# Storing each bfloat16 part once, pairing key batches in the halves of the PE array, and normalising rows on ScalarE

## The diff under test

Each of the six parts (three for queries, three for keys) is stored once, with one DMA per batch, and the repetition is made when `attend` loads: six pieces per half of the partitions, each piece for both units of a batch, so 14 loads per batch instead of 10, and three batches are loaded ahead at the start instead of five units. The keys take batches in pairs: their 64 latent channels occupy the two halves of the PE array's rows (or columns, for the turn). Rows are normalised by ScalarE as scale x row + bias in queries, keys and cosine. The bias of the attention's output is added to the residual in `attend` instead of in `project`, by GpSimd in both.

```diff
-        COPIES = (Q_COPIES + ((5, 1, 2, False),) if queries else ...
-        STORES = len(COPIES) + has_v
+        FIRST_PART = 3 if keys else 0
+        STORES = 1 + has_v
...
-                for row, count, part, repeated in COPIES:
...
-                    sp.dma_start(dst, some).then_inc(stored[u], 16)
+                dst = m.qk_dram[bass.ds(b, 1), FIRST_PART:FIRST_PART + 3 * NQ, :, :, :, :]\
+                    .rearrange("o r d x p t -> (o d x p) r t")
+                sp.dma_start(dst, parts[:, u, :, :]).then_inc(stored[u], 16)
...
+            if act_norm:
+                nc.vector.scalar_tensor_tensor(out=drop[:, :], in0=stat[:, :, 0], scalar=-1.0, in1=rstd[:, :],
+                                               op0=ALU.mult, op1=ALU.mult).then_inc(drop_made, 1)
...
             def step(j, u):
-                run(normalize, j, u, 2)
+                if plain:
+                    run(normalize, j, u, 2)
...
+            def turn_pair(j, u):
+                b = j * RING + u
+                pe.wait_ge(normed, b * TT + 2 * TT)
+                if past(b - 2):
+                    pe.wait_ge(x_ready, b - 2)
+                for t in range(TT):
+                    for h in range(2):
+                        i = nc.tensor.matmul(turn[u // 2][W * h:W * h + W, t * P:(t + 1) * P], xn[:, u + h, t, :],
+                                             m.ident[:, :], start=True, stop=True)
+                i.then_inc(turned, 2)
...
+            def product_pair(j, u):
+                b = j * RING + u
+                pe.wait_ge(x_ready, b + 2)
+                if past(b):
+                    pe.wait_ge(multiplied, b * 2)
+                for wx, out in ((wq, pq), (wq2, pq2)):
+                    for h in range(2):
+                        i = nc.tensor.matmul(out[h][:, 0:T], wx[W * h:W * h + W, :], xT[u + h], start=True, stop=True)
+                i.then_inc(q_ready, 2)
+                if past(b):
+                    pe.wait_ge(v_taken, b)
+                for t in range(TT):
+                    for h in range(2):
+                        i = nc.tensor.matmul(pv[h][:, t * D:(t + 1) * D], xT[u + h][:, t * P:(t + 1) * P],
+                                             wv[W * h:W * h + W, :], start=True, stop=True)
+                i.then_inc(v_ready, 2)
...
+            def take_pair(j, u):
...
+                nc.scalar.activation(x_turned[:, u // 2, :], turn[u // 2][:, 0:T], ACT.Identity, scale=gain[:, :],
+                                     bias=shift[:, :]).then_inc(x_ready, 2)
...
+            def normalize_rows(j, u):
...
+                    if queries:
+                        nc.scalar.activation(xn[:, u % XN, t, :], row_of(src, n), ACT.Identity, scale=rr[:, one],
+                                             bias=drop2[:, one]).then_inc(normed, 1)
+                        nc.scalar.activation(row_of(m.y, n), row_of(src, n), ACT.Identity, scale=rstd[:, one],
+                                             bias=drop[:, one])
+                    else:
+                        nc.scalar.activation(xn[:, u % XN, t, :], row_of(src, n), ACT.Identity, scale=rstd[:, one],
+                                             bias=drop[:, one]).then_inc(normed, 1)
...
+        PIECES = ((qst, 0, 0, 3), (qst, 0, 3, 2), (qst, 0, 5, 1), (kst, 3, 0, 3), (kst, 4, 3, 2), (kst, 5, 5, 1))
+        STACK_DMAS, MROW_DMAS = 2 * len(PIECES) + 2, 2
...
+            def load(j, k, x):
+
+                b, g = j * BATCHES + k // 2, k // 2
+                for st, part, row, count in PIECES:
+                    src = m.qk_dram[bass.ds(b, 1), part:part + count, :, x, :, :].rearrange("o r d p t -> (o r d) (p t)")
+                    r0 = HALF * x + row * HD
+                    sp.dma_start(st[r0:r0 + count * HD, k:k + 2, :, :].rearrange("c k p t -> c (k p t)"), src)\
+                        .then_inc(stack_in[g], 16)
...
-            for k in range(LEAD):
-                load(0, k)
+            for k in range(0, 6, 2):
+                load(0, k, 0)
+                load(0, k, 1)
             bring_max(0, 0)
...
-                if has_unit(j, k, LEAD):
-                    if past(s - 2):
-                        sp.wait_ge(pv_done, s * 2 - 4)
-                    load(j + (k + LEAD) // RING, (k + LEAD) % RING)
+                if k % 2 and has_unit(j, k, 5):
+                    if past(s - 1):
+                        sp.wait_ge(pv_done, s * 2 - 2)
+                    load(j + (k + 5) // RING, (k + 5) % RING, 0)
+                if k % 2 == 0 and past(s) and has_unit(j, k, 4):
+                    load(j + (k + 4) // RING, (k + 4) % RING, 1)
...
-                    pe.wait_ge(stack_in[k], (j + 1) * (STACK_DMAS * 16))
+                    pe.wait_ge(stack_in[k // 2], (j + 1) * (STACK_DMAS * 16))
```

More of the change, by code:

```diff
@@ L165, in project @@
         src, stat, rstd = (m.lat, m.lat_stat, m.lat_rstd) if keys else (m.x, m.x_stat, m.x_rstd)
-        xn = sb("xn", [P, 2, TT, W])
+        XN = 4 if keys else 2
+        xn = sb("xn", [P, XN, TT, W])
         qk = sb("qk", [P, RING, NQ, T])
@@ L171, in project @@
         else:
-            x_turned = sb("xT", [W, 2, T])
-            xT = [x_turned[:, u % 2, :] for u in range(RING)]
+            x_turned = sb("xT", [P, 2, T])
+            xT = [x_turned[W * (u % 2):W * (u % 2) + W, u // 2, :] if keys else x_turned[:, u % 2, :] for u in range(RING)]
         rest = sb("rest", [P, 2, NQ, T])
-        parts = sb("parts", [P, RING, NQ, 3, T], bf16)
+        parts = sb("parts", [P, RING, 3 * NQ, T], bf16)
         if has_v:
@@ L178, in project, with row_of, part @@
             v_ready, v_taken = sem("v_ready"), sem("v_taken")
+        act_norm = not plain
+        if act_norm:
+            drop, drop_made = sb("drop", [P, NT]), sem("drop_made")
+        def row_of(a, n):
+            return a[:, bass.ds(n, 1), :].rearrange("p o d -> p (o d)")
+        def part(u, i):
+            if keys:
+                return parts[:, u, 2 - i:3 - i, :]
+            return parts[:, u, i:6 - i:5 - 2 * i, :] if NQ == 2 else parts[:, u, i:i + 1, :]
         turn = [ps(f"turn{u}", [P, 512]) for u in range(2)]
@@ L187, in project @@
         stored = [sem(f"stored{u}") for u in range(RING)]
[L191 to L194, removed]
-        STORES = len(COPIES) + has_v
+        FIRST_PART = 3 if keys else 0
+        STORES = 1 + has_v
         ordered = sem("ordered")
         if plain or rope:
-            wq = sb("wq", [W, D])
+            wq = sb("wq", [P, D])
         if plain or keys:
-            wv = sb("wv", [W, D])
-            pv = ps("pv", [P, 512])
+            wv = sb("wv", [P, D])
+            pv = [ps(f"pv{u}", [P, 512]) for u in range(2 if keys else 1)]
         if plain:
@@ L220, in project @@
             pq, pq2 = [ps(f"pq{u}", [P, 512]) for u in range(2)], [ps(f"pqr{u}", [P, 512]) for u in range(2)]
-            wq2 = sb("wq2", [W, D])
-            gain = sb("gain", [W, 1])
+            wq2 = sb("wq2", [P, D])
+            gain = sb("gain", [P, 1])
             cos_t, sin_t = sb("cos", [P, T]), sb("sin", [P, T])
@@ L227, in project @@
         if queries:
-            rr = sb("rr", [P, NT])
+            rr, drop2 = sb("rr", [P, NT]), sb("drop2", [P, NT])
             wd = sb("wd", [P, LAT])
@@ L234, in project @@
         if keys:
-            shift = sb("shift", [W, 1])
-            loads += [(wq[:, :], w["wkT"]), (wq2[:, :], w["wkrT"]), (wv[:, :], w["wvT0"]),
-                      (gain[:, :], w["lg"]), (shift[:, :], w["lb"])]
+            shift = sb("shift", [P, 1])
+            for r in (slice(0, W), slice(W, P)):
+                loads += [(wq[r, :], w["wkT"]), (wq2[r, :], w["wkrT"]), (wv[r, :], w["wvT0"]),
+                          (gain[r, :], w["lg"]), (shift[r, :], w["lb"])]
         N_LOADS = len(loads)
@@ L269, in store @@
                 sp.wait_ge(low, b + 1)
-                all_parts = parts[:, u, :, :, :].rearrange("p n k t -> p (n k) t")
-                for row, count, part, repeated in COPIES:
[L272 to L275, removed]
-                    sp.dma_start(dst, some).then_inc(stored[u], 16)
+                dst = m.qk_dram[bass.ds(b, 1), FIRST_PART:FIRST_PART + 3 * NQ, :, :, :, :]\
+                    .rearrange("o r d x p t -> (o d x p) r t")
+                sp.dma_start(dst, parts[:, u, :, :]).then_inc(stored[u], 16)
             steps(sp, lambda j, u: run(store, j, u, -LAG))
@@ L294, in rotated @@
                 nc.gpsimd.tensor_tensor(qk[:, u, 0, :], a1[:, u % 2, :], a2[:, u % 2, :], ALU.add).then_inc(qk_ready, 1)
[L296 to L301, removed]
             def lowest(j, u):
@@ L305, in lowest @@
                 pool.wait_ge(middle, b + 1)
-                nc.gpsimd.tensor_tensor(parts[:, u, :, 2, :], rest[:, u % 2, :, :], parts[:, u, :, 1, :],
+                nc.gpsimd.tensor_tensor(part(u, 2), rest[:, u % 2, :, :], part(u, 1),
                                         ALU.subtract).then_inc(low, 1)
@@ L311, in step @@
                     run(rotated, j, u, 0)
```

(119 more changed lines are left out.)

## The program it belongs to

```python
# layer 0: "plain" projection and attention
xw = einsum('bhtd,hde->bhte', x_h, w_att_val)        # x_h: the heads of layernorm(x)
att = softmax(einsum('bhte,bhse->bhts', xw, x_h) / sqrt(d))
o = einsum('bhts,bhsd->bhtd', att, vx) ... @ out_w.T + out_b
# layer 0, feed-forward block: "queries", "keys", "causal" attention, then 4 experts
q = rope(rmsnorm(layernorm(x)) @ Wq.T)
latent = layernorm(rmsnorm(layernorm(x)) @ Wdkv.T, ln_g, ln_b)     # 64 channels
k, v = rope(latent @ Wuk.T), latent @ Wuv.T
out = softmax(where(causal, q @ k.T / sqrt(8), -inf)) @ v ...
# layer 1: "cosine" projection and attention, then 8 experts with capacity
qkv = layernorm(x) @ Wqkv
q, k = rms_norm(q, q_scale), rms_norm(k, k_scale)
out = softmax(q @ k.T * scale) @ v ... @ Wproj + bproj
```

## Where the time went without the edit

| what | us |
|---|---|
| median of 3 runs | 2403.57 (2401.45 to 2403.6) |
| the profiled execution | 2402.34 |
| its span | 2400.5 |
| PE, DVE, ScalarE, GpSimd busy | 1779.3, 1604.3, 1335.4, 791.3 |
| high parts of 32 batches, first to last start: plain | 30.6 to 134.7 |
| the same: queries | 567.1 to 660.3 |
| the same: keys | 681.5 to 801.2 |
| the same: cosine | 1548.8 to 1691.5 |

### Its profile

The page is one execution under the profiler, slowest core; times in us unless marked ns, Lnnn a source line. Parts: engine busy times, 40 slices in busy tenths (PEclk is TensorE's granted clock), DMA queues, the critical chain, the costliest instruction groups (busy, mean ns, idle before and its releaser), DMA issues. The chain is left out here.

```text
span 2400.5 us, 58412 instructions
## 1 busy us (share of the span) xinstructions
PE 1779.3 (74%) x18220; PEld 1165.8 (49%) x18220; DVE 1604.3 (67%) x3058; ACT 1335.4 (56%) x2447; POOL 791.3 (33%) x1492
## 2 busy tenths in 40 slices
PE   4749999995579688888854299366599999851897
PEld 2424444443457455555534288233244444451786
DVE  7549999987946477777743033599699999753232
ACT  3538888883323376777621044277588888820343
POOL 5510000002423355555536354233100000046354
PEclk9559999998955599999965599678799999955999
DMA  6863333322434422222202466466422222132441
GB/s 187 265 179 112 104 112 101 112 83 78 132 103 138 127 79 79 76 78 79 65 27 86 143 218 217 110 193 200 142 83 80 79 81 80 43 122 77 134 122 53
DMA packets 350459, 274.98 MB, mean 115 GB/s; under 512 B 86707, under 2 KB 299599, under 8 KB 350336
## 3 DMA queue, kind: packets, MB, share of 16 engines
q1 hardware_dynamic: 339008, 248.40, 34.7%
q0 software_dynamic: 11328, 25.04, 3.0%
HBM read 142.03 MB, written 132.47 MB: 114 GB/s over the span
## 5 line engine op out<-in xcount | busy, mean ns | idle before, releaser
L976 DVE TENSOR_REDUCE plain_neg<-plain_max 128x4 f32<-128x1024 f32 x512 | 607.6, 1220 | 86.2 <-PE plain_max L766 83.8
L1085 ACT ACTIVATE plain_prob<-plain_exp 128x1024 f32<-128x1024 f32 x512 | 510.2, 1023 | 51.4 <-PE plain_exp L855 45.4
L976 DVE TENSOR_REDUCE causal_neg<-causal_max 128x6 f32<-128x768 f32 x256 | 238.9, 955 | 92.5 <-PE causal_max L773 91.2
L868 PE MATMUL plain_exp<-plain_prob,plain_vst 128*9 128x256 f32 x4096 | 271.4, 383 | 31.0 <-ACT plain_prob L1085 30.9
L1046 POOL TENSOR_TENSOR plain_msp<-plain_neg,plain_nil 128x16 bf16<-128x16 f32 x128 | 28.2, 220 | 706.3 <-DVE plain_neg L976 706.3
L766 PE MATMUL plain_max<-kept_kst,kept_qst 48*128 48x256 bf16 x2048 | 193.1, 278 | 87.9 <-DVE plain_neg L976 49.2
L1085 ACT ACTIVATE causal_prob<-causal_exp 128x768 f32<-128x768 f32 x256 | 197.0, 809 | 68.6 <-PE causal_exp L855 66.5
L855 PE MATMUL plain_exp<-kept_qst,kept_kst 50*128 50x256 bf16 x2048 | 200.5, 274 | 1.7 <-ACT plain_prob L1085 0.5
L1055 POOL TENSOR_SCALAR_AFFINE_SELECT causal_prob<-causal_prob 128x512 f32<-128x512 f32 x256 | 162.4, 634 | 0.0
L868 PEld LDWEIGHTS plain_exp<-plain_prob,plain_vst 128*9 128x9 f32 x4096 | 87.0, 90 | 145.6 <-ACT plain_prob L1085 64.7
L766 PEld LDWEIGHTS plain_max<-kept_kst,kept_qst 48*128 48x128 bf16 x2048 | 77.6, 95 | 146.1 <-DVE plain_neg L976 75.6
(11 more groups left out here) (306 smaller groups left out, 3895.8 us busy)
## 6 DMA issues: line engine op xcount, KB each, us to landing
kept_qst<-qk_stacks SPq DMA_DIRECT2D x384, 96.0 KB, 2.4
kept_kst<-qk_stacks SPq DMA_DIRECT2D x384, 96.0 KB, 2.3
e_wx<-w_experts SPq DMA_DIRECT2D x35, 514.5 KB, 4.1
slots<-plain_empty SPq DMA_DIRECT2D x16, 645.0 KB, 3.3
e_tok<-slots SPq DMA_DIRECT2D x40, 258.0 KB, 2.8
plain_vst<-v_rows SPq DMA_DIRECT2D x128, 72.0 KB, 2.4
e_tok<-places SPq DMA_DIRECT2D x35, 258.0 KB, 2.9
qk_stacks<-plain_parts SPq DMA_DIRECT2D x64, 128.0 KB
```

The costliest lines, as they stand in the source:

```text
L868: i = nc.tensor.matmul(place[32 * g:32 * g + VW, q0:T], vst[:, k, kt, h, :], prob[:, h // 2, h % 2, T * kt:T * kt + T - q0], start=kt == 0 ...
L976: nc.vector.tensor_reduce(neg[:, k % 2, :, :, p].rearrange("p t x -> p x t"), scores, AX.X, ALU.max, negate=True).then_inc(s_read, 1)
L1085: nc.scalar.activation(prob[:, p, :, 0:SW], exp_ring[EXP_AT[p]][:, :, 0:SW], ACT.Exp, scale=SCALE)\
```

## Forecast, written ahead of the run

Expected limits: PE in plain, ScalarE in queries, PE waiting for DVE in keys; ScalarE at about 4.1 us a batch in cosine. 2403.6 - 20 - 12 - 45 - 14 + 27 - 5 (store tails), about 2335 us, range 2295 to 2378.

## On the chip

Run time went up by 2.7%.

The changed kernel takes 2466.45 us (median of 3 runs, 2465.51 to 2469.0) against 2403.57 before: a ratio of 1.0267, with a 95% interval of 1.0244 to 1.0290. It is slower by 63 us, where 2335 us were forecast. The profiled execution has a span of 2463.8 us, against 2400.5.

What follows compares the result with a forecast made beforehand.

Steps and rivals of the forecast that it cites:

- Queries, 12 us back: Query projection: four DVE operations per batch move to ScalarE, which then limits at about 2.6 us a batch against 3.0.
- Keys, 45 us back: Key projection: pairing halves PE's 3.9 us per batch; with PE waiting for DVE over score banks, 4.9 us per pair.
- Cosine, 14 us back: Cosine projection: two normalisations of 922 ns each leave DVE; ScalarE's work becomes about 4.1 us a batch, against 4.65.
- Plain, 20 us back: Plain projection: bytes per batch fall from 0.93 to 0.54 MB; PE then limits, 2.9 us a batch against 3.5.
- The attention stages, 27 us lost: Start of three attention stages: 42 loads queue instead of 25, delaying first exponentials some 9 us each time.
- The strongest way to end slower: Keys: float32 halves do not overlap, a pair takes 10 us instead of 7.8; about 2450 us in all; slower 0.06.

## Afterwards

### Why the prediction was wrong

The main cause of the measured outcome: the normalisation was put last in ScalarE's step, behind the split of the middle parts, which waits for DVE's subtraction, which stands behind work that needs PE's products, while PE has the turn of the next normalised batch ahead of its products. This ring made a step of the queries 5.7 us long (176.1 us for 31 steps) instead of 3.0, which costs 83 us, and it withheld most of what the keys and the cosine projection could gain. With the normalisation moved to the beginning of ScalarE's step and nothing else changed, the kernel took 2324.5 us instead of 2466.5; with four buffers instead of two in the queries alone, 2387.4; with the rows back on DVE and the rest of the change kept, 2337.6. So with the ring open, ScalarE in place of DVE is worth 13 us of the whole kernel, and most of what the change can give comes from its other parts. The 2324.5 us also lie near the forecast of 2335, in part by luck: against its terms the queries then gave 9 us too little and the cosine projection 5 us more.

The Trainium skill says, in "TensorE: Matmul & The Clock Gate", section "Architectural detail: the array is 16× 32×32, not 1× 128×128", that the queues of ScalarE and VectorE are strictly first in, first out. The trace agrees: in each step ScalarE idles 3.1 us ahead of the middle split, with the rows of the next batch, which need nothing from DVE, standing behind it.

Point by point:

- **Queries, 12 us back: 83 us lost.** The step that failed is "ScalarE ... will become the limit at about 2.6 us a batch". It added up ScalarE's operations, took their place in its queue for harmless, and put ScalarE's waits at nothing. The sum itself held: with four buffers ScalarE was busy 54.6 of 60 us in steps of 2.86 us, which is 2.6 us a batch (four activations of 478 ns, which start 385 ns apart, are 1.5 us of it). The rest of such a step, 0.25 us, was its wait for DVE's subtraction (5.3 us in those 60). So even with the ring open the move to ScalarE gives the queries 3 to 5 us (88.6 and 90.0 us for 31 steps, 93.2 before), not 12.
- **Keys, 45 us back: 8 us.** That two batches run in the halves of the array for the price of one was right: eight matmuls of a pair's turn took 1.12 us, where four of one batch took 1.11 us before. But the same ring stood here: PE waited 3.4 to 4.0 us for the normalised rows in each pair, and a pair took 7.6 us on average, from turn to turn, instead of the forecast 4.9. With the rows on DVE again the keys gave back 43.4 us against the kernel before. With the normalisation first in ScalarE's step they gave back 45.6, and a pair took 5.1 us; PE still waited 1.4 to 2.7 us a pair there for the normalised rows, so the wait for DVE over the score banks, which the forecast gave as the limit, isn't what that trace shows. The turns before, of one batch each, and after, of a pair:

```profile
746.92 1.11 PE L453 MATMUL keys_turn<-kept_ident,keys_xn 128*64 128x128 f32 x4
```

```profile
801.82 1.12 PE L459 MATMUL keys_turn<-kept_ident,keys_xn 128*64 128x128 f32 x8 [3.62 <-ACT keys_xn L646]
809.50 1.12 PE L459 MATMUL keys_turn<-kept_ident,keys_xn 128*64 128x128 f32 x8 [3.70 <-ACT keys_xn L646]
```

- **Cosine, 14 us back: 2.3 us.** ScalarE was busy 50.9 of 60 us and still waited in its order. With the normalisation first in its step it was busy 98 of 100, and the stage gave back 19.3 us. The forecast's own terms, 4.65 and 4.1 us a batch over 31 steps, make 17 us and not 14.
- **Plain, 20 us back: 24.5 us.** That storing the parts once takes DMA off the path was right: its share fell from 0.87 to 0.66, and the waits for the stores, 20.0 us on DVE and 10.4 on ScalarE between 60 and 110 us before, are gone. The limit named in its place was not: PE at half clock was expected, but the granted clock was 1.00 instead of 0.50. DVE is the limit, with 18.2 of 20 us.
- **The attention stages, 27 us lost: about 11.** The 42 loads took 18.9 us to issue in the third attention, where 25 took 13.6, and the first exponentials began 6 us later than before, not 9; the stretches that hold the three attentions lost 2.4, 3.7 and 4.5 us as a whole. Issue times of the third attention after, which answer to the earlier trace rows:

```profile
1756.60 1.97 SPq L777 DMA_DIRECT2D kept_qst<-qk_stacks  x3
1758.61 1.04 SPq L777 DMA_DIRECT2D kept_kst<-qk_stacks  x3
...
1774.97 0.55 SPq L781 DMA_DIRECT2D plain_vst<-v_rows  x1
1775.56 13.73 SPq L789 DMA_DIRECT2D kept_qst<-plain_mrow  x6
```

- **The strongest way to end slower** was sought in pairs that do not overlap. They overlapped; the kernel was slower for another reason.

How much of the queries' loss is the clock? PE ran most steps at a granted clock of 0.50, the lower of the two levels (1.2 GHz), while it waited 2.8 us of every 5.9. Matmuls of three steps of the changed kernel:

```profile
584.00 0.44 PE L449 MATMUL queries_turn<-kept_ident,queries_xn 128*128 128x128 f32 x2 [2.79 <-ACT queries_xn L641]
584.28 0.60 PE L496 MATMUL queries_pq<-queries_xT,queries_wq 128*128 128x256 f32 x2
589.03 0.69 PE L449 MATMUL queries_turn<-kept_ident,queries_xn 128*128 128x128 f32 x2 [2.78 <-ACT queries_xn L641]
589.51 1.06 PE L496 MATMUL queries_pq<-queries_xT,queries_wq 128*128 128x256 f32 x2
594.96 0.69 PE L449 MATMUL queries_turn<-kept_ident,queries_xn 128*128 128x128 f32 x2 [2.79 <-ACT queries_xn L641]
```

The step that began with matmuls as short as those of the kernel before took 5.03 us, the next one 5.93. So the slower clock accounts for about 0.9 us of a slow step (a little more, since the last products of the quicker step were slow again, 0.96 us against 0.65 before), and the ring for about 2 us above the 3.0 of before even where the matmuls are fast. The clock is a consequence: with the wait for the normalised rows gone it was 1.00.

### What to carry to other kernels

Moving an operation to an idle engine moves it into that engine's order: ask which wait now stands ahead of it, and whether what waits for its result leads back to that wait; moving the normalisation from the end of ScalarE's step to its head was worth 142 us here, without an instruction less. Work that depends on nothing late belongs at the head of a step, or needs enough buffers to run well ahead. When a stage slows and no engine in it is busy for much over half the time, follow one step through the timeline until it closes before blaming a duration.

### What the runs showed of the hardware

The bias addition by GpSimd had lengthened DVE's normalisation of the cosine rows. The normalisation in the tile view (durations min/median/max in ns, first and last start), of the kernel before, with GpSimd adding the bias to the same rows in the same stage:

```profile
L347 DVE TENSOR_SCALAR cosine_xn<-kept_rows,kept_x_stat,kept_x_rstd x64: 335/721/1187, 1538.2 to 1675.4; 128x128 f32 x48, 128x128 f32<-128x128 f32 x16
```

and of the kernel with the rows on DVE, where the bias is added in the attention stage:

```profile
L345 DVE TENSOR_SCALAR cosine_xn<-kept_rows,kept_x_stat,kept_x_rstd x64: 333/342/1199, 1480.9 to 1608.1; 128x128 f32 x48, 128x128 f32<-128x128 f32 x16
```

The median falls from 721 to 342 ns for the same operation. No run moved the bias alone, but the trace of the kernel before tells the cases apart: 6 of its 64 normalisations ran beside no GpSimd operation, with a median of 341 ns, 31 beside the bias addition alone, with 718, and 27 beside the bias addition and the split, with 1126. With the bias gone from the stage 37 ran alone, with 335 ns, and 27 beside the split, with 1125. Thirty-one times 0.38 us is an estimate of 12 us, near the 10 us by which that stage was shorter. In the plain stage the opposite came about. The subtraction on DVE, with a median of 682 ns before, met GpSimd's subtraction in 6 of 32 batches before and in 30 of 32 after. Its median was 1306 ns in those 6 and 680 in the 25 that ran alone, and GpSimd's own median rose from 1154 to 1280 ns. The subtraction after:

```profile
L415 DVE TENSOR_TENSOR plain_rest<-plain_qk,plain_parts x32: 680/1270/1356, 31.9 to 110.7; 128x512 f32<-128x512 f32 x32
```

That stage's new limit is DVE, in part by this. The Trainium skill, in "SBUF — State Buffer", section "Who interferes with whom", states that a DVE instruction with two SBUF inputs contends with a GpSimd instruction that reads SBUF; the two subtractions are such a pair, and the longer durations where they overlap agree, though no run here took the overlap away by itself.
